# Local layers: the shift by one token made by copies on SP's queue, and normalization on ScalarE

### What does this kernel compute?

```python
def shift_tokens(t):
    a, s = jnp.split(t, 2, -1)
    s = jnp.pad(s, ((0, 0), (1, 0), (0, 0)))[:, :-1]
    return jnp.concatenate([a, s], -1)

def ffn_layer(x, g, bln, W1, b1, W2, b2):
    mu = x.mean(-1, keepdims=True)
    var = ((x - mu) ** 2).mean(-1, keepdims=True)
    xn = (x - mu) / jnp.sqrt(var + 1e-05) * g + bln
    hg = xn @ W1 + b1
    a, gate = jnp.split(hg, 2, -1)
    return a * jax.nn.gelu(gate, approximate=False) @ W2 + b2

for i in range(DEPTH):      # DEPTH = 6, x has 128 channels
    x = attn_layer(shift_tokens(x), Wqkv[i], q_scale[i], k_scale[i], Wo[i]) + x
    x = ffn_layer(shift_tokens(x), ln_g[i], ln_b[i], W1[i], b1[i], W2[i], b2[i]) + x
```

### Which lines change?

The shift matrices and their matmuls on PE are gone. SP makes the shifted tile in SBUF by three DMAs: the upper channels one partition down, their first row from the tile before (or zeros), and the lower channels unchanged. VectorE takes the moments from that tile in one operation. GpSimd makes the bias as well, -mean/deviation, and ScalarE normalizes the 128 channels in one activation. SP's loop goes by the same rounds as the other engines; in each, the copies of the values come first. The PSUM bank that held the shifted half is no longer held from the shift to the normalization.

```diff
+            def shifted_tokens_there(eng, T):
+                eng.wait_ge(s_xs[T % 2], 3 * 16 * (T // 2 + 1))
...
         @block.sync
...
-            for n in range(items):
+            def shift_values(n):
                 T, u, t, b = place(n)
                 sp.wait_ge(s["v_sb"], n + 1)
...
+            def shift_tokens(T):
+                sp.wait_ge(s["x1_full"], T + 1)
+                if T >= 2:
+                    sp.wait_ge(s["fn"], T - 1)
+                kept, moved, k = slice(0, D // 2), slice(D // 2, D), T % 2
+                before = x1[P - 1:P, (T - 1) % 3, moved] if T % WT else zeros[P - 1:P, moved]
+                sp.dma_start(xs[1:P, k, moved], x1[0:P - 1, T % 3, moved]).then_inc(s_xs[k], 16)
+                sp.dma_start(xs[0:1, k, moved], before).then_inc(s_xs[k], 16)
+                sp.dma_start(xs[:, k, kept], x1[:, T % 3, kept]).then_inc(s_xs[k], 16)
+
+            for i in rounds:
+                if is_item(i - V):
+                    shift_values(i - V)
+                if is_tile(i - Y):
+                    shift_tokens((i - Y) // NG)
...
         @block.tensor
             def turn_x(T):
...
-                if T * NG + X - NORMALIZE >= 0:
-                    pe.wait_ge(s["fn"], (T * NG + X - SHIFT) // NG + 1)
                 pe.transpose(px, XF[:, t], ident[:]).then_inc(s["x_ps"], 1)
...
-            def shift_tokens(T):
-
-                pe.wait_ge(s["x1_full"], T + 1)
-                if T:
-                    pe.wait_ge(s["hidden"], T)
-                mm = pe.matmul(pshift, shift[:], x1[:, T % 3, D // 2:D], start=True, stop=(T % WT == 0))
-                if T % WT:
-                    mm = pe.matmul(pshift, last[P - 32:P, :], x1[P - 32:P, (T - 1) % 3, D // 2:D], start=False, stop=True)
-                mm.then_inc(s["shifted"], 1)
...
         @block.scalar
+            def normalize(T):
+                shifted_tokens_there(act, T)
+                act.wait_ge(s["f_nmr"], T + 1)
+                if T:
+                    act.wait_ge(s["fnT_ps"], T)
+                act.activation(fn[:], xs[:, T % 2], ACT.Identity, bias=nmr[:], scale=rstd[:]).then_inc(s["fn"], 1)
...
             for i in rounds:
+                if is_tile(i - NORMALIZE):
+                    normalize((i - NORMALIZE) // NG)
                 if is_pair(i - GUESS):
                     take_logs((i - GUESS) // 2)
...
         @block.vector
             def moments(T):
-                dve.wait_ge(s["x1_full"], T + 1)
-                dve.bn_stats(stats[:, 0], x1[:, T % 3, 0:D // 2])
-                dve.wait_ge(s["shifted"], T + 1)
-                dve.bn_stats(stats[:, 1], pshift).then_inc(s["f_stats"], 1)
+                shifted_tokens_there(dve, T)
+                dve.bn_stats(stats[:], xs[:, T % 2]).then_inc(s["f_stats"], 1)
+                if T:
+                    dve.wait_ge(s["f_nmr"], T)
                 dve.wait_ge(s["f_stats"], T + 1)
-                dve.bn_aggr(mv[:], stats[:].rearrange("p a c -> p (a c)")).then_inc(s["f_mv"], 1)
-
-            def normalize(T):
-                dve.wait_ge(s["f_rstd"], T + 1)
-                for src, f in ((x1[:, T % 3, 0:D // 2], slice(0, D // 2)), (pshift, slice(D // 2, D))):
-                    f = dve.scalar_tensor_tensor(fn[:, f], src, mv[:, 0:1], rstd[:].broadcast_to([P, D // 2]),
-                                                 ALU.subtract, ALU.mult)
-                f.then_inc(s["fn"], 1)
+                dve.bn_aggr(mv[:], stats[:]).then_inc(s["f_mv"], 1)
...
         @block.gpsimd
             def deviation(T):
...
                 pool.wait_ge(s["f_var"], T + 1)
+                if T:
+                    pool.wait_ge(s["fn"], T)
                 pool.tensor_tensor(rstd[:], vr[:], half[:], ALU.pow).then_inc(s["f_rstd"], 1)
+                pool.wait_ge(s["f_rstd"], T + 1)
+                pool.tensor_scalar(nmr[:], mv[:, 0:1], rstd[:], -1.0, ALU.mult, ALU.mult).then_inc(s["f_nmr"], 1)
```

More of the change, by code:

```diff
@@ L304, in __init__ @@
         self.masks, self.identb = tile("w_masks", [P, 2, P], BF16), tile("w_identb", [P, P], BF16)
-        self.shift, self.last = tile("w_shift", [P, P]), tile("w_last", [P, P])
         self.w = w
@@ L311, in loads @@
             [(self.scales[:, 0].rearrange("p j c -> p (j c)"), w["scales"][0].broadcast_to([P, 4 * WD])),
-             (self.rot0[:], w["rot"]), (self.masks[:], w["wmask"]), (self.identb[:], w["identb"]),
-             (self.shift[:], w["shift"]), (self.last[:], w["last"])]
+             (self.rot0[:], w["rot"]), (self.masks[:], w["wmask"]), (self.identb[:], w["identb"])]
 def windowed_layers(nc, XF, ident, w, held):
@@ L333, in windowed_layers @@
         wqkv, scales, rot0, masks, identb = held.wqkv, held.scales, held.rot0, held.masks, held.identb
-        shift, last = held.shift, held.last
         wo = m.sb("wo", [P, 2, INNER // P, D])
@@ L359, in windowed_layers @@
         x1b = m.sb("x1b", [P, 2, D])
-        stats, mv = m.sb("stats", [P, 2, 6]), m.sb("mv", [P, 2])
-        vr, rstd = m.sb("vr", [P, 1]), m.sb("rstd", [P, 1])
+        stats, mv = m.sb("stats", [P, 6]), m.sb("mv", [P, 2])
+        vr, rstd, nmr = m.sb("vr", [P, 1]), m.sb("rstd", [P, 1]), m.sb("nmr", [P, 1])
+        xs = m.sb("xs", [P, 2, D])
         fn, fnT = m.sb("fn", [P, D]), m.sb("fnT", [P, P])
@@ L366, in windowed_layers @@
         psS, psO = m.ps("psS", [P, 2, 512]), m.ps("psO", [P, 2, 512])
-        px, py, pshift, pfnT, pgate = psF[:, 0:P], psF[:, 0:P], psF[:, 0:D // 2], psF[:, 0:P], psF
+        px, py, pfnT, pgate = psF[:, 0:P], psF[:, 0:P], psF[:, 0:P], psF
         py2 = psO[:, 1, 3 * P:4 * P]
@@ L373, in windowed_layers @@
             clamped logs guess gg xgg corr rinv qk_added qk_rot qkT qkT_sb scores maxes probs zs rz scaled prT_ps prT_sb pv
-            oT_sb y x1_full x1b shifted f_stats f_mv f_var f_rstd fn fnT_ps fnT_sb gate gelu up hidden y2 x2_full""".split()
+            oT_sb y x1_full x1b f_stats f_mv f_var f_rstd f_nmr fn fnT_ps fnT_sb gate gelu up hidden y2 x2_full""".split()
         s = {n: m.sem(n) for n in names}
@@ L377, in windowed_layers @@
         s_vs = [m.sem(f"vs{k}") for k in range(VS)]
+        s_xs = [m.sem(f"xs{k}") for k in range(2)]
         block = ctx.enter_context(nc.Block())
@@ L578, in _ @@
                     project(i - QK)
-                if is_tile(i - SHIFT):
-                    shift_tokens((i - SHIFT) // NG)
                 if is_tile(i - Y2):
@@ L758, in add_y @@
                 dve.wait_ge(s["y"], T + 1)
-                if T >= 2:
-                    dve.wait_ge(s["shifted"], T - 1)
                 if T >= 3:
@@ L798, in _ @@
             for i in rounds:
-                if is_tile(i - NORMALIZE):
-                    normalize((i - NORMALIZE) // NG)
                 if is_item(i - TURN_P):
@@ L2288, in constants @@
     c["wmask"] = np.stack([first, m], 1).astype(bf16)
-    c["shift"] = np.eye(P, k=1, dtype=np.float32)
-    c["last"] = np.zeros((P, P), np.float32)
-    c["last"][P - 1, 0] = 1.0
     off = np.arange(3 * P)[None, :] - P - np.arange(P)[:, None]
```

### What did one profiled run look like?

One profiled execution on the slowest core, in us unless ns is written; L12 is line 12 of the kernel. 1 busy time (PEld: TensorE's weight loads), 2 busy tenths in 40 slices (PEclk: granted clock), 3 DMA queues, 4 the chain that ended last, 5 costly groups with the idle time before them and its releaser, 6 DMA issues. The chain is left out here.

```text
span 1403.2 us, 43244 instructions; the slowest of 8 cores (1385.5 to 1403.2 us)
## 1 busy us (share of the span) xinstructions
PE 1128.2 (80%) x16917; PEld 790.7 (56%) x16917; DVE 978.6 (70%) x2505; ACT 765.4 (55%) x1823; POOL 519.5 (37%) x891
## 2 busy tenths in 40 slices
PE   3745674679998652399999699989999999999985
PEld 1524553546655621166666267767777767777764
DVE  4368774777773095378886498778878878878851
ACT  1122221146666201177776277777778877878862
POOL 2210001011111102000000487777777877877850
PEclk9868775869999585689999699999999999999995
DMA  8142000000000000533320311222122122121100
GB/s 237 52 76 46 1 1 2 18 3 5 4 4 4 20 0 1 140 94 105 123 73 27 121 37 33 78 62 72 38 58 82 29 65 79 31 60 33 33 25 10
DMA packets 51205, 69.53 MB, mean 50 GB/s; under 512 B 12656, under 2 KB 42874, under 8 KB 50060
## 3 DMA queue, kind: packets, MB, share of 16 engines
q1 hardware_dynamic: 45436, 53.82, 13.7%
q10 hardware_dynamic: 5568, 12.95, 3.2%
HBM read 46.58 MB, written 4.13 MB: 36 GB/s over the span
## 5 line engine op out<-in xcount | busy, mean ns | idle before, releaser
L845 POOL TENSOR_TENSOR w_turned<-w_tc,w_tsn 128x512 f32<-128x512 f32 x120 | 152.8, 1273 | 8.4 <-DVE w_tsn L720 8.2
L457 PE MATMUL w_psQK<-w_wqkv,w_xsT 128*128 128x512 f32 x240 | 128.8, 619 | 9.7 <-DVE w_tsn L720 9.0
L1412 ACT ACTIVATE a_prT<-a_psE 128x512 f32<-128x512 f32 (+1 forms) x192 | 101.1, 580 | 65.0 <-PE a_psE L1255 64.0
L630 ACT ACTIVATE w_pr<-w_psS,w_nmax 128x64 f32<-128x64 f32 x480 | 112.2, 317 | 43.8 <-DVE w_nmax L735 41.4
L873 POOL TENSOR_TENSOR w_qk<-w_turned,w_rn 128x512 f32<-128x512 f32 x120 | 128.1, 1067 | 8.2 <-POOL w_rn L860 0.4
L1686 DVE CUSTOM_DVE_ANT_0 c_z<-c_ps,c_bt 128x1024 f32<-128x1024 f32 x80 | 97.1, 1215 | 12.5 <-DMA c_bt<-bias 12.3
L1660 ACT ACTIVATE c_pr<-c_z,c_nmax 128x1024 f32<-128x1024 f32 x80 | 91.4, 1143 | 24.8 <-DVE c_nmax L1686 24.7
L742 DVE TENSOR_REDUCE w_zs<-w_pr 128x4 f32<-128x256 f32 x120 | 49.3, 411 | 69.8 <-ACT w_pr L630 69.8
L717 DVE TENSOR_TENSOR w_tc<-w_psQK,w_rot 128x512 f32<-128x512 f32 x120 | 81.8, 682 | 15.2 <-ACT w_sq L598 14.7
L1603 PEld LDWEIGHTS c_ps<-ident,c_pr 128*128 128x128 f32 x640 | 72.1, 146 | 35.8 <-issue 32.4
L1603 PE MATMUL c_ps<-ident,c_pr 128*128 128x128 f32 x640 | 91.8, 289 | 0.0
(11 more groups left out here) (348 smaller groups left out, 2944.5 us busy)
## 6 DMA issues: line engine op xcount, KB each, us to landing
c_bt<-bias SPq DMA_DIRECT2D x16, 768.0 KB
w_vs<-w_v SPq DMA_DIRECT2D x120, 96.0 KB, 2.1
w_wqkv<-Wqkv_dram ACTq DMA_DIRECT2D x4, 1536.0 KB, 8.0
w_vs<-w_v SPq DMA_DIRECT2D x96, 32.0 KB, 1.9
V<-x_dram SPq DMA_DIRECT2D x4, 512.0 KB, 6.6
ln_w1T<-e_w1T_dram SPq DMA_DIRECT2D x1, 2048.0 KB
ln_w<-e_w_dram SPq DMA_DIRECT2D x1, 2048.0 KB
qst<-a_rows SPq DMA_DIRECT2D x128, 2.2 KB
```

What stands on the lines that cost most here:

```text
L457: pe.matmul(psQK[:], xsT[:, WIN + t * P:WIN + (t + 1) * P], wqkv[:, b, u, 0:2 * GW], start=True, stop=True)\
L630: e = act.activation(pr[:, n % PR, c, keys], psS[:, c, keys], ACT.Exp, bias=nmax[:, n % 2, c, f:f + 1])
L845: pool.tensor_tensor(turned[:, n % 3], tc[:, n % 2].rearrange(flat), tsn[:, n % 2].rearrange(flat), ALU.add)\
L1412: act.activation(prT[:, j % 2, u, 0:width], psE[n % BANKS][:, 0:width], ACT.Exp).then_inc(s["probs"], 1)
```

### What were the times without the change?

| what | value |
|---|---|
| time, median of 3 runs | 1408.11 us (1407.68 to 1445.37) |
| span of the profiled execution, slowest core | 1403.2 us (cores 1385.5 to 1403.2) |
| busy over the span: PE, DVE, ACT, POOL | 80%, 70%, 55%, 37% |
| busy from 1000 to 1100 us, inside the local layers: PE, DVE, ACT, POOL | 95.78, 80.09, 77.45, 77.70 us |
| granted TensorE clock in that stretch | 0.98 |
| share of the DMA engines' time in that stretch | 0.20 |

### What was predicted before the run?

VectorE, busiest after TensorE, was taken to set the length of its normalizing round. A 1.65 us later rotation less 0.65 us saved gave 1.0 us a tile, times 30 tiles 30 us: 1438 us, range 1416 to 1464.

### Did it help?

Slower: a run takes 7.8% more time than it did.

The changed kernel took 1515.63 us (median of 4 runs, 1512.87 to 1551.12), beside 1407.89 us for the kernel before: a ratio of 1.078, 95% interval 1.0753 to 1.0806. It is slower by 107.7 us. In some executions the cores of one die run at a lower clock and take some per cent longer (1551.12 us here, 1445.37 us before); the ratio leaves these out, so it is not the quotient of the two medians. The forecast was 1438 us, range 1416 to 1464.

What follows compares the result with a forecast made beforehand.

Steps and rivals of the forecast that it cites:

- The mechanism of the wait: On VectorE: the moments wait for three token copies issued behind the values' two; closing addition, sums and rotation shift 1.65 us.
- The wait: VectorE's rotation in the round of the moments: at about 992.8 instead of 991.16, 1.65 us later a tile.
- one travel time: DMA copies on SP's queue: 2.1 us from issue to landing, so the last, issued at about 989.65, lands at 991.75.
- The 1.0 us from landing to rotation: VectorE from the moments to the rotation: 1.0 us, an estimate, instead of 1.4, since the addition no longer waits for TensorE.
- The gain: VectorE's normalizing round: two operations removed, so it shortens by about 0.65 us a tile; the rest meets ScalarE's squares.
- the sum, 1.0 us a tile times 30: Whole kernel: 1.65 us of wait less 0.65 us of gain a tile, over 30 tiles, 30 us slower: 1438 us.
- The other side of the forecast: Other engines fill the stall with later rounds' work; -0.3 us a tile is left, about 1400 us.

### Why was the prediction wrong?

The main cause of the measured loss is one wait of 2.7 us in each of the 30 tiles: VectorE, in its fixed order, comes to the moments before the three DMA copies that make the shifted tile have landed, and TensorE's weighing (probabilities by values) waits behind it for the closing addition. With the same instructions and only the moments (and the two steps after them) placed later, the kernel took 1414.74 us instead of 1515.63. Some 59 us of the loss is the wait and some 50 us is TensorE's clock, which falls because of the gap: with two matmuls that nothing reads put into the gap the kernel took 1465.27 us.

- **The mechanism of the wait was right.** The forecast had SP issue the token copies behind the two copies of the values, VectorE wait for them in front of the moments, and the closing addition, the sums and the rotation shift behind it. That is what the trace shows, and the copies alone, with the normalization left on VectorE, took 1517.64 us.
- **The wait was undersized by a quarter.** The forecast was that the rotation comes 1.65 us later (its terms add up to 1.6); it came 2.26 us later. From the values' leaving ScalarE to the landing the forecast had 4.4 us: the issues of four copies at 0.58 us, and 2.1 us of travel for the last, as long as a copy of the values travels. Measured were 5.07 us. The term that was off is the travel of the first token copy, 127 rows of 256 bytes: it was issued 1.27 us after the values (1.2 in the forecast), and VectorE started 3.80 us after that, in 29 of 30 tiles within 3.79 to 3.85 us, whether the last copy was issued 1.37 or 1.6 us behind it. While the 127 rows move, the DMA engines move 18 GB/s, against 131 GB/s in the copies of the values just before. The forecast gave all copies one travel time. What a copy of 128 rows would have taken in its place was not measured. The 1.0 us from landing to rotation held. The Trainium skill, in "DMA: Bandwidth & Descriptors", section "Anatomy of one DMA — SWDGE (gpsimd) path", puts the fixed cost of a transfer on GpSimd's path at about 2 us, most of it completion; on SP's queue the copies of the values, 2.1 us, are of that size, and the copy of 127 rows took 1.7 us more, about what its 32,512 bytes take at the measured 18 GB/s (1.8 us, an estimate).
- **The gain was oversized by about a half.** The forecast took 0.65 us a tile for taking the normalization off VectorE. The round did shorten by 0.65 us, from 4.15 to 3.50, but the next one gave 0.23 back. The normalization on ScalarE alone, with the shift left on TensorE, gained 0.40 us a tile and took 1398.34 us, 0.45% less than the kernel before (interval 0.06 to 0.84%): a tile then takes 18.17 us, of which TensorE is busy for 18.13.
- **The step that failed outright: the sum, 1.0 us a tile times 30, was made at the full clock.** The sum at full clock should have been 2.26 - 0.65 + 0.23 = 1.84 us a tile, which over 29 tiles is 53 us and would have given about 1461 us. The forecast has no term for TensorE's clock; it put the clock's share at nothing without a reason, and did not ask what a gap of 3 us does in an engine that is busy for more than 98% of a tile. Cut into 29 stretches, from the sum x1 of one tile to that of the next, the stage has 22 with a granted clock below 1.00, against 5 before. In one that was looked at it fell to 0.50, 1.2 GHz of 2.4, for nearly 7 us, and that tile took 23.3 us instead of 20.4. With the two unread matmuls in the gap the kernel took 1465.27 us, close to the 1461; the 50 us from there to 1515.63 is what the missing term measured, nearly half of the loss. The Trainium skill describes such a case in "TensorE: Matmul & The Clock Gate", section "HAM oscillation — how this bites in real kernels": a matmul loop that waits for DMA loses its clock in the wait and starts the next part slowly, every time. The trace agrees in kind, but not in each tile: 7 of the 29 stretches kept 1.00.
- **The other side of the forecast did not come.** It had the other engines use the stall to work ahead. They could not: in the gap PE, VectorE, ScalarE and GpSimd all stand idle for about 2 us, as VectorE waits for the copies and the others wait behind it.

### What carries over to other kernels?

A copy on a DMA queue in place of a matmul on TensorE needs a distance in the consumer's order of what the issues ahead of it, its own issues and its travel take together, here 5 us from the values to the landing. The travel is to be read for each shape: here 2.1 us was that of other copies, and 127 rows of 256 bytes took 3.8. The consumer belongs behind the operations that others wait for, not ahead of them. Where TensorE is nearly always busy, a new wait that leaves it idle for some microseconds is to be priced twice, once as the wait and once for the clock; in this kernel the two were of about one size. The useful part of a change of several parts may be the small one: here the move to ScalarE gained 0.45% by itself (0.06 to 0.84%).

### What did the runs show of the hardware that was not expected?

- The same gap of about 3 us does not always cost the clock. In the tile that starts at 1126.12 us the four engines idled as in the one from 1360.78 us, but the clock stayed at 1.00 and the tile took 20.40 us instead of 23.34. Once at 0.50, the clock stayed there from about 1367.8 to 1374.6 us, although TensorE was busy in nearly all of it.
- A DMA of 127 rows of 256 bytes within SBUF moved at 18 GB/s, and the engine that waited for it and two copies behind it started 3.80 us after its issue began. Copies of the values (96 or 32 rows of 1 KB) were there 2.0 to 2.1 us after theirs.
- A DMA of a single row of 256 bytes within SBUF took SP longer to issue, 0.90 us in the median of 24 (0.65 to 0.93), than one of 127 such rows (0.64 us) or of 96 rows of 1 KB (0.52 us). This did not delay the landing.
- Adding work to the busiest engine, two matmuls a tile that nothing reads, made the changed kernel 3.3% faster.
